# Bias copies one by one, and the high part of a tile in two instructions

**Trace summary.** The page is one execution under the profiler, slowest core; times in us unless marked ns, Lnnn a source line. Parts: engine busy times, 40 slices in busy tenths (PEclk is TensorE's granted clock), DMA queues, the critical chain, the costliest instruction groups (busy, mean ns, idle before and its releaser), DMA issues.

```text
span 1814.2 us, 16986 instructions
## 1 busy us (share of the span) xinstructions
PE 1662.1 (92%) x6396; PEld 1164.4 (64%) x6396; DVE 1446.5 (80%) x1388; ACT 745.4 (41%) x749; POOL 254.3 (14%) x127
## 2 busy tenths in 40 slices
PE   0088799997999999999999999999999999999997
PEld 0043354443444456888888888888788787877876
DVE  6988899999999967776666655665888888888886
ACT  0000011111111133445444444444677767677774
POOL 0000000000000011001000000000122434435242
PEclk7589999999999999999999999999999999999999
DMA  9999999999999973666666666656998989899893
GB/s 393 421 385 421 421 421 421 421 421 422 421 422 421 421 302 101 207 196 195 198 203 194 194 197 200 193 191 198 362 318 304 309 295 322 296 315 305 295 319 111
DMA packets 181393, 551.12 MB, mean 304 GB/s; under 512 B 13440, under 2 KB 14464, under 8 KB 148544
## 3 DMA queue, kind: packets, MB, share of 16 engines
q1 hardware_dynamic: 177824, 541.38, 80.9%
q0 software_dynamic: 2480, 8.13, 1.3%
q10 hardware_dynamic: 1008, 0.53, 0.1%
HBM read 545.79 MB, written 4.19 MB: 303 GB/s over the span
## 4 chain that ended last, share of the span: by engine, by line
PE 72%; DVE 11%; DMA 11%; issue 3%; ACT 2%; POOL 0%; SPq 0%; ACTq 0%; DVEq 0%; POOLq 0%
PE quad L463 21%; PE bank L518 10%; PE bank L520 9%; PE bank L519 9%; DMA kept<-adj_blocks 6%; PE quad L519 5%; PE quad L520 5%; PE quad L518 5%; DMA ring<-adj_blocks 4%; DVE lo L933 3%; DVE colsum L914 3%; ACT hi L737 2%; PE quad L585 1%; PE quad L586 1%; PE quad L587 1%
## 5 line engine op out<-in xcount | busy, mean ns | idle before, releaser
L933 DVE TENSOR_TENSOR lo<-ring,hi 128x2048 fp32r<-128x2048 f32 x206 | 471.8, 2297 | 252.7 <-ACT f L748 204.0
L737 ACT ACTIVATE hi<-ring 128x2048 fp32r<-128x2048 f32 x206 | 395.1, 1918 | 361.9 <-DMA ring<-adj_blocks 245.5
L518 PE MATMUL bank<-hi,x1s 128*128 128x512 f32 x1016 | 408.8, 402 | 16.4 <-DVE lo L933 14.9
L520 PE MATMUL bank<-hi,x1s 128*128 128x512 f32 x1016 | 396.4, 390 | 0.0
L519 PE MATMUL bank<-lo,x1s 128*128 128x512 f32 x816 | 318.3, 390 | 0.0
L463 PE MATMUL quad<-kept,feat 128*128 128x512 f32 x656 | 295.8, 603 | 21.1 <-DMA kept<-adj_blocks 21.1
L463 PEld LDWEIGHTS quad<-kept,feat 128*128 128x128 f32 x656 | 124.7, 193 | 183.3 <-issue 157.3
L518 PEld LDWEIGHTS bank<-hi,x1s 128*128 128x128 f32 x1016 | 190.7, 188 | 70.9 <-DVE lo L933 25.0
L914 DVE TENSOR_TENSOR colsum<-colsum,kept 128x2048 f32<-128x2048 f32 x93 | 213.2, 2292 | 13.5 <-DMA kept<-adj_blocks 11.6
L715 ACT ACTIVATE part<-quad 128x512 f32<-128x512 f32 x72 | 39.1, 595 | 443.9 <-PE quad L463 443.9
L520 PEld LDWEIGHTS bank<-hi,x1s 128*128 128x128 f32 x1016 | 190.7, 188 | 41.3
(11 more groups left out here) (147 smaller groups left out, 1831.4 us busy)
## 6 DMA issues: line engine op xcount, KB each, us to landing
ring<-adj_blocks SPq DMA_DIRECT2D x412, 512.0 KB, 5.3
kept<-adj_blocks SPq DMA_DIRECT2D x147, 1024.0 KB, 14.9
ring<-adj_blocks SPq DMA_DIRECT2D x56, 1024.0 KB, 14.7
pool<-adj_blocks SPq DMA_DIRECT2D x53, 1024.0 KB, 14.6
more<-adj_blocks SPq DMA_DIRECT2D x100, 512.0 KB, 6.0
xt<-x_t SPq DMA_DIRECT2D x8, 512.0 KB, 14.2
xin<-x POOLq DMA_DIRECT2D x16, 256.0 KB, 3.4
out<-y POOLq DMA_DIRECT2D x15, 256.0 KB, 6.3
```

The source lines that it names most:

```text
L518: pe.matmul(acc[:, :], fh, ah, start=start and c == 0, stop=False, skip_group_check=True)
L520: mm = pe.matmul(acc[:, :], fl, ah, start=False, stop=stop and c == KC - 1, skip_group_check=True)
L737: ins = act.activation(hi[:, n % NHI], raw(slot_of2[n]), ACT.Copy)
L933: ins = dve.tensor_tensor(flat(low(n)), flat(raw(slot_of2[n])), flat(hi[:, n % NHI]).bitcast(f32), ALU.subtract)
```

**Starting point.**

| | before |
|---|---|
| median of 3 runs | 1817.14 us |
| profiled execution, time / span | 1816.1 / 1814.2 us |
| TensorE matmuls busy | 1662.1 us (92%) |
| VectorE busy | 1446.5 us (80%) |
| ScalarE busy | 745.4 us (41%) |
| GpSimd busy | 254.3 us (14%) |
| DMA | 551.12 MB, mean 304 GB/s |

**Task.**

```python
def _L0_gnn_ref(x, adj, weight):
    a_tilde = adj + jnp.eye(N)
    d = rsqrt(jnp.sum(adj, axis=1) + 1e-6)
    return (d[:, None] * a_tilde * d[None, :]) @ (x @ weight)

def _L1_gnn_ref(states, adj, ...):
    msg = relu((adj @ states) @ W_msg.T + b_msg)
    return _gru_cell(msg, states, W_ih, W_hh, b_ih, b_hh)   # r, z sigmoid; n tanh; (1 - z) * n + z * h

x = _layernorm(x + _L0_gnn_ref(x, adj, w0))     # x: (8192, 128), adj: (8192, 8192), float32
x = _layernorm(x + _L1_gnn_ref(x, adj, ...))
```

**Change tried.** Seven things are altered. (1) From the fourth tile of the third sweep on, the high part is written by two ScalarE instructions: the first half waits for a new semaphore `half_tile`, raised by TensorE in the middle (c == 1) of the tile three before, the second half for that tile's end. (2) The four bias copies of a row stand one each behind the tiles 1, 2, 3 and 4 after its end, not all four behind tile 5, and each gate matmul group waits for its own copy. (3) The new state is computed as n*z - (z - 2)*h (with z here the complement of the reference's): the term (z - 2)*h is made behind tile 10 (`u_step`), and behind tile 11 two instructions are left where there were three. (4) The last layer norm's output step moves from tile 14 to tile 15. (5) For the last row but one that step stands after `last_sum`. (6) The last row's bias copies stand behind its last four tiles. (7) Semaphores are renamed and counted accordingly.

```diff
--- before.py
+++ after.py
@@ -195,7 +195,7 @@
         gru_at[i] = g
 
     last_row, G, HW = rows3[-1], NT - 1, W // 2
-    assert end3[last_row] == NN - 1 and last_row in rows2 and gru_at[rows3[-2]] + 14 < NN
+    assert end3[last_row] == NN - 1 and last_row in rows2 and gru_at[rows3[-2]] + 15 == NN
 
     norm_rows = whole[::-1] + rows2
     norm_no = {i: q for q, i in enumerate(norm_rows)}
@@ -356,6 +356,7 @@
         supp_done, feat0_ready, prod_done, evicted, seeded, half_done, last_out = (
             sem("supp_done"), sem("feat0_ready"), sem("prod_done"), sem("evicted"), sem("seeded"),
             sem("half_done"), sem("last_out"))
+        half_tile = sem("half_tile")
         hi_ready, lo_ready, tile_done = sem("hi_ready"), sem("lo_ready"), sem("tile_done")
         first_done, tall_ready, turned = sem("first_done"), sem("tall_ready"), sem("turned")
         own_ready = sem("own_ready")
@@ -373,8 +374,8 @@
         nmul_done, npre_ready, n_ready = sem("nmul_done"), sem("npre_ready"), sem("n_ready")
         diff_done, new_ready = sem("diff_done"), sem("new_ready")
         out_ready = sem("out_ready")
-        halves_done, half_sum, last_u, last_stored = (
-            sem("halves_done"), sem("half_sum"), sem("last_u"), sem("last_stored"))
+        halves_done, half_sum, u_done, last_stored = (
+            sem("halves_done"), sem("half_sum"), sem("u_done"), sem("last_stored"))
 
         def group_left(eng, g):
 
@@ -518,6 +519,8 @@
                     pe.matmul(acc[:, :], fh, ah, start=start and c == 0, stop=False, skip_group_check=True)
                     pe.matmul(acc[:, :], fh, al, start=False, stop=False, skip_group_check=True)
                     mm = pe.matmul(acc[:, :], fl, ah, start=False, stop=stop and c == KC - 1, skip_group_check=True)
+                    if c == 1 and n >= N2:
+                        mm.then_inc(half_tile, 1)
                 return mm
 
             def layer0(n):
@@ -589,10 +592,10 @@
             def h_step(i):
                 g = gru_no[i]
                 pe.wait_ge(x1t_split, g + 1)
-                pe.wait_ge(gates_seeded, g + 1)
                 if g == 0:
                     pe.wait_ge(w_split, 1)
                 for c in range(KC):
+                    pe.wait_ge(gates_seeded, KC * g + c + 1)
                     mm = gates(c, g_hidden, x1th, x1tl, whhh_s, whhl_s, False)
                 mm.then_inc(h_done, 1)
 
@@ -622,8 +625,8 @@
 
             def last_h(h):
                 pe.wait_ge(x1t_split, G + 1)
-                pe.wait_ge(gates_seeded, G + 1)
                 for c in (2 * h, 2 * h + 1):
+                    pe.wait_ge(gates_seeded, KC * G + c + 1)
                     gates(c, g_hidden, x1th, x1tl, whhh_s, whhl_s, False)
 
             def last_msg(h):
@@ -732,8 +735,15 @@
                     act.wait_ge(sum_done, held[12 + n] + 1)
                     if early_unit(*T1[held[12 + n]]):
                         act.wait_ge(prod_done, product_no[T1[held[12 + n]]])
+                elif n < N2 + NHI:
+                    act.wait_ge(tile_done, n - NHI + 1)
                 else:
+
+                    act.wait_ge(half_tile, n - NHI - N2 + 1)
+                    act.activation(hi[:, n % NHI, 0:2], raw(slot_of2[n])[:, 0:2], ACT.Copy)
                     act.wait_ge(tile_done, n - NHI + 1)
+                    act.activation(hi[:, n % NHI, 2:4], raw(slot_of2[n])[:, 2:4], ACT.Copy).then_inc(hi_ready, 1)
+                    return
                 ins = act.activation(hi[:, n % NHI], raw(slot_of2[n]), ACT.Copy)
                 if n >= N2:
                     ins.then_inc(hi_ready, 1)
@@ -775,16 +785,14 @@
                     act.wait_ge(h_done, g)
                 act.activation(x1th[:, :], p_x[:, :], ACT.Copy).then_inc(x1t_ready, 1)
 
-            def seed_gates(i):
+            def seed_gates(i, c):
                 g = gru_no[i]
                 if g == 0:
                     act.wait_ge(y_ready, NT)
                     act.wait_ge(bias_ready, 1)
                 else:
                     act.wait_ge(npre_ready, g)
-                for c in range(KC):
-                    ins = act.activation(quad[:, c, :], bias4[:, :, :].rearrange("p q d -> p (q d)"), ACT.Copy)
-                ins.then_inc(gates_seeded, 1)
+                act.activation(quad[:, c, :], bias4[:, :, :].rearrange("p q d -> p (q d)"), ACT.Copy).then_inc(gates_seeded, 1)
 
             def msg_step(i):
                 g = gru_no[i]
@@ -847,9 +855,12 @@
                     x1_hi(i)
                 if n == N2 // 4:
                     split_weights()
+                for c in range(KC):
+                    i = gru_row(n, 1 + c)
+                    if i is not None:
+                        seed_gates(i, c)
                 i = gru_row(n, 5)
                 if i is not None:
-                    seed_gates(i)
                     x1t_step(i)
                 i = gru_row(n, 7)
                 if i is not None:
@@ -860,8 +871,8 @@
                 i = gru_row(n, 11)
                 if i is not None:
                     n_step(i)
-                if n == NN - 3:
-                    seed_gates(last_row)
+                if n >= NN - 4:
+                    seed_gates(last_row, n - NN + 4)
             x1t_step(last_row)
             last_relu(0)
             last_rz(0)
@@ -1035,22 +1046,27 @@
                 g = gru_no[i]
                 dve.wait_ge(rz_ready, g + 1)
                 if g:
-                    dve.wait_ge(diff_done, 2 * g)
+                    dve.wait_ge(new_ready, g)
                 dve.tensor_tensor(gn[:, :, :], g_hn, rz[:, :, 0, :], ALU.mult).then_inc(nmul_done, 1)
                 dve.wait_ge(nmul_done, g + 1)
                 dve.tensor_tensor(gn[:, :, :], gn[:, :, :], g_in, ALU.add).then_inc(npre_ready, 1)
 
-            def new_step(i):
-                g = gru_no[i]
-                h = xin[:, g % 2]
-                dve.wait_ge(n_ready, g + 1)
+            def u_step(i):
+
+                g = gru_no[i]
+                dve.wait_ge(rz_ready, g + 1)
                 if g:
                     dve.wait_ge(out_ready, g)
-                dve.tensor_tensor(newt[:, :, :], h, gn[:, :, :], ALU.subtract).then_inc(diff_done, 1)
-                dve.wait_ge(diff_done, 2 * g + 1)
-                dve.tensor_tensor(newt[:, :, :], newt[:, :, :], rz[:, :, 1, :], ALU.mult).then_inc(diff_done, 1)
-                dve.wait_ge(diff_done, 2 * g + 2)
-                dve.scalar_tensor_tensor(newt[:, :, :], h, 2.0, newt[:, :, :], ALU.mult, ALU.subtract).then_inc(new_ready, 1)
+                dve.scalar_tensor_tensor(newt[:, :, :], rz[:, :, 1, :], -2.0, xin[:, g % 2], ALU.add, ALU.mult)\
+                   .then_inc(u_done, 1)
+
+            def new_step(i):
+                g = gru_no[i]
+                dve.wait_ge(n_ready, g + 1)
+                dve.tensor_tensor(gn[:, :, :], gn[:, :, :], rz[:, :, 1, :], ALU.mult).then_inc(diff_done, 1)
+                dve.wait_ge(u_done, g + 1)
+                dve.wait_ge(diff_done, g + 1)
+                dve.tensor_tensor(newt[:, :, :], gn[:, :, :], newt[:, :, :], ALU.subtract).then_inc(new_ready, 1)
 
             def out_stats(i):
                 g = gru_no[i]
@@ -1095,23 +1111,22 @@
                    .then_inc(msg_split, 1)
 
             def last_npre(h):
-
                 own = slice(2 * h, 2 * h + 2)
                 dve.wait_ge(rz_ready, G + 1 + h)
-                dve.wait_ge(diff_done, 2 * G)
+                dve.wait_ge(new_ready, G)
                 dve.tensor_tensor(gn[:, own, :], g_hn[:, own, :], rz[:, own, 0, :], ALU.mult).then_inc(nmul_done, 1)
                 dve.wait_ge(nmul_done, G + 1 + h)
                 dve.tensor_tensor(gn[:, own, :], gn[:, own, :], g_in[:, own, :], ALU.add).then_inc(npre_ready, 1)
                 dve.wait_ge(out_ready, G)
                 dve.scalar_tensor_tensor(newt[:, own, :], rz[:, own, 1, :], -2.0, xin[:, G % 2, own, :], ALU.add, ALU.mult)\
-                   .then_inc(last_u, 1)
+                   .then_inc(u_done, 1)
 
             def last_newt(h):
                 own = slice(2 * h, 2 * h + 2)
                 dve.wait_ge(n_ready, G + 1 + h)
                 dve.tensor_tensor(gn[:, own, :], gn[:, own, :], rz[:, own, 1, :], ALU.mult).then_inc(diff_done, 1)
-                dve.wait_ge(last_u, h + 1)
-                dve.wait_ge(diff_done, 2 * G + 1 + h)
+                dve.wait_ge(u_done, G + 1 + h)
+                dve.wait_ge(diff_done, G + 1 + h)
                 dve.tensor_tensor(newt[:, own, :], gn[:, own, :], newt[:, own, :], ALU.subtract).then_inc(new_ready, 1)
 
             def last_norm(h):
@@ -1174,6 +1189,9 @@
                 i = gru_row(n, 9)
                 if i is not None:
                     npre_step(i)
+                i = gru_row(n, 10)
+                if i is not None:
+                    u_step(i)
                 i = gru_row(n, 11)
                 if i is not None:
                     new_step(i)
@@ -1182,10 +1200,11 @@
```

(3 more changed lines are left out.)

**After the run.** Faster: a run takes 1.3% less time than it did.

The changed kernel takes 1794.06 us (median of 4, 1793.22 to 1794.49) against 1817.2 us before (median of 4): ratio 0.9872, 95% interval 0.9857 to 0.9888, 23.1 us less. The profiled executions have spans of 1814.2 and 1791.3 us, 22.9 us apart.

The account below looks back on a forecast made before the run. TensorE was taken to set the third sweep's pace, idle 15 us, about 2.5 us of it remaining. Of 0.8 us winnable per row, 16 times 0.7 gives 11 us less: 1806 us, range 1800 to 1814 us.

Parts of the forecast that it names:

- the high part would end about 0.9 us earlier: ScalarE, third sweep: starting half the 1.92 us high part early ends it some 0.9 us sooner wherever ScalarE idly awaited the release.
- 0.7 us of VectorE's work would leave the late spot: VectorE, new state: one instruction of 0.69 us moves to an earlier tile, which the earlier high part makes room for.
- The wait of 0.65 us for the low part: TensorE, third sweep: it waits 0.65 us for a low part that comes late behind three new-state instructions.
- some 1.0 us idle per row, 15 us in all: TensorE, third sweep: idle 2.3 us in 80, so about 1.0 us per 31.7 us row, 15 us over 16 rows.
- the 0.9 and 0.7 us exceed the 0.8 us that can be won: Third sweep, per row: the two savings are more than the 0.8 us winnable, so most of it should come.
- About 2.5 us were taken off: TensorE, third sweep: of 15 us idle, about 2.5 us would remain at the second sweep's rate, 0.4 us in 80.
- 0.7 of the remaining 0.8 us per row was counted: Third sweep: most of the winnable 0.8 us per row should come, 16 times 0.7, or 11 us.
- the transfers named as what would hold back the rest: Third sweep: transfers at a DMA share of 0.91 must run slightly faster and will give some waits back.
- The way to the other side: Transfers can't serve earlier reads; the second instruction costs 0.05 us on some 147 tiles: 1824 us. Slower by over 0.2%: 0.06.
- The bias copies: ScalarE: four copies, 2.14 us in one piece ahead of a high part, become pieces of about 0.5 us.

**Why the prediction was right in its mechanism and wrong in its size.**

The prediction was 1806 us, 11 us less, with a range of 1800 to 1814 us. The kernel takes 1794.06 us, 23.1 us less, below the range.

**The main cause.** In the third sweep TensorE stopped twice in nearly every row of tiles (14 of 16), for 1.5 us together, at the end of a chain that ran without a pause on VectorE and began with ScalarE waiting for a buffer of the high part. Starting half of the high part early shortens that chain by 0.85 us, and computing the new state with one late instruction fewer by 0.57 us. With only the early half the kernel took 1803.09 us against 1816.19 us before (13.1 us less), with only the shorter state arithmetic and the moved output step 1807.48 us (8.7 us less), and 1807.19 us with the output step left in its place; 13.1 and 8.7 are 21.8 us, nearly the whole 23.1 us. A row of tiles went from 31.70 to 30.20 us, and TensorE has no idle time on record between 1360 and 1760 us.

**Right: the two parts that work, and nearly their sizes.** It was said that the high part would end about 0.9 us earlier and that 0.7 us of VectorE's work would leave the late spot. Alone, the early half saved 0.85 us per row and the state arithmetic 0.57 us. The late instructions take 0.66 us less, and 0.09 us of it is lost again, since the moved instruction takes longer than the 0.43 us pause into which it goes. The chain, though, is longer than was said. The wait of 0.65 us for the low part right behind the state instructions is the main stop in only 2 of the 14 rows. In the other twelve the large stop, 0.92 to 0.96 us on record, comes one tile later, behind the row's sum and the layer norm's statistics, which stand on VectorE between the two low parts.

**Wrong: the idle time that could be won.** This step failed: "some 1.0 us idle per row, 15 us in all". It was taken from the column of busy time, 77.70 of 80 us. A matmul is recorded as 0.39 us long while matmuls start 0.227 us apart, so each stop hides its first 0.16 us behind the record of the matmul ahead of it, and a stop shorter than that isn't seen. The first matmul after a stop also holds up the next by 0.11 us, recorded as a longer matmul of 0.50 us, which counts as busy. In a typical row the recorded idle time was 0.96 us, and the starts gave 1.23 us for the large stop and 0.30 us for one of which the timeline shows no idle time: 1.5 us. The prediction held that the 0.9 and 0.7 us exceed the 0.8 us that can be won; measured, 0.85 and 0.57 us don't quite fill 1.5 us, and in the changed kernel one matmul per row is still 0.03 to 0.06 us late. The count of matmul starts, 1742 in 400 us before and 1827 after, shows the gain of 4.9% (31.70 / 30.20 gives 5.0%) where the busy column shows 3.2%.

The Trainium skill, page "Perfetto Trace Analysis", section "Identifying the Most-Contended Engine", says that TensorE's matmul busy share is not a good measure of how close a kernel is to its limit, because matmuls are pipelined, and that the share in which weight loads are busy is one of the two measures to use instead. The traces here agree: weight loads were busy 316.18 of 400 us before and 333.11 after, 5.4% more, near the 4.9% more matmuls.

**Wrong: two deductions.** About 2.5 us were taken off as idle time that would remain, because the second sweep leaves 0.4 us in 80; after the change the third sweep leaves 0.00 in 80, so that rate was no floor here. And 0.7 of the remaining 0.8 us per row was counted, with the transfers named as what would hold back the rest. They did not. ScalarE's waits for transfers grew from 4.0 to 14.7 us between 1300 and 1760 us, and not one ended in a stop of TensorE. With the right idle time and no deductions the sum is 14 rows of 1.5 us, 21 us, against 22.9 us between the two spans; the rest lies mostly around the last row, where two more stops, 0.35 and 0.50 us on record, are gone as well.

**The way to the other side was not near.** The prediction's strongest case for a slower kernel was that the transfers can't serve the earlier reads and that the second instruction costs 0.05 us of pace on every tile, which gave 1824 us. With the halves in place but both behind the old release, the kernel took 1817.17 us against 1816.22 us, and a row took 0.09 us more, where 0.05 us on each of its nine or ten tiles would be about 0.5 us: the cost of the split (2.00 us for 1.92) counts about once per row, where the chain passes through a high part. Shares of the transfers rose only from 0.91 to 0.93, at 320 for 307 GB/s.

**The bias copies.** They were said to turn from one piece of 2.14 us into pieces of about 0.5 us, with no price. Moved apart in the kernel before they brought nothing (1817.03 against 1816.19 us), and the changed kernel with the four copies back in one block takes 1794.16 us, against 1794.06 us with them apart. The high part behind the block is not on the chain.

**What to carry to other kernels.**

When TensorE is the engine that sets the pace, measure its stops from start to start of its matmuls, less the usual step, and not by its idle or busy column: here the stops were worth 1.5 us per row where the record showed 0.96. Where a stop recurs, follow its chain back to the buffer whose release it began with. Releasing half a buffer early shortens such a chain just as an instruction taken out of it does (0.85 and 0.57 us per row here), and the two add up until the stop is used up. Work between tiles that isn't on the chain, here the bias copies, can stay where it is.

**What the runs showed of the hardware that was not expected.**

After a stop the first matmul delays the next: 0.34 us from start to start in place of 0.23, with a record of 0.50 us in place of 0.39, whether the stop was 0.19 or 1.1 us beyond a step. (At the two stops of 0.65 us on record it was 0.31 us, with a record of 0.47.) At a granted clock of 1.00, the cost of a stop thus had a part of about 0.1 us that didn't grow with its length.

Copying 1024 numbers per partition on ScalarE takes 1.06 us on record, and a second such copy starts 0.96 us behind the first, so two take 2.00 us against 1.92 us for one copy of 2048. Splitting such a copy cost only 0.08 us.

Transfers that were busy 0.91 of the time at 307 GB/s delivered 320 GB/s at a share of 0.93 over 400 us, and 331 GB/s at 0.95 over the stretch from 1520 to 1600 us, without stopping TensorE. A share above 0.9 was no sign that the sweep was at their limit; the first sweep of the same kernel moved 421 GB/s in its steady stretch, in larger transfers (1024 KB each, for 512 KB).
